# Self attention's probabilities made transposed from a second score product, instead of turned

## The chip, the cores and the metric

The kernel runs on one core of one Trainium2 chip. The metric is the device time of one execution in microseconds (us). A core has a matrix engine (TensorE, PE in the rows; its weight loads are PEld), a vector engine (VectorE, DVE), an activation engine (ScalarE, ACT), a general engine (GpSimd, POOL) and a queue that issues transfers (SyncE, SP). Each works through its own list in order; they wait for each other through semaphores. SBUF is the on-chip memory, PSUM the accumulator memory that TensorE writes.

## The reference

One decoder layer, 16 sequences of 64 tokens, 512 wide. Three blocks, each with a residual and a layer norm:

```
q, k, v = x @ Wq, x @ Wk, x @ Wv            # 32 query heads, 8 key heads of 16; rotary on q and k
scores  = einsum(qg, k) / sqrt(16), causal   # per sequence 64 x 64, four query heads share a key head
out     = einsum(softmax(scores), v) @ Wo
x = layernorm(x + out)
x = layernorm(x + linear_cross_attention(x, ctx))   # on x as 64 channels x 512 positions; softmax of q over a head's channels, of k over positions
x = layernorm(x + moe_ffn(x))                # 16 experts, top 4, one shared expert
```

## The kernel before

Two sequences (128 token rows) make a pair; there are 8 pairs. After the weights are split into fp16 pieces, `attention(0)` does the self attention of pair 0 alone. Then comes one loop of ten iterations (`walk`); iteration j does the cross attention of pair j (keys, then queries), the self attention of pair j+1 and what is left of pairs j-1 and j-2 (cross attention's end, the gate). Iterations 0 to 6 carry a self attention, 7 to 9 don't. Iterations 2 to 5 are a hardware loop of one body. The expert stage follows and is not touched.

An iteration has eight units u = 0..7. In each, one key tile goes through `k_product` (PE), `k_max` (DVE), `k_exp` (ACT), `k_turn` (PE), `k_out` (ACT), and query tiles through `q_product`, `q_max` and a subtraction (DVE), `q_exp` (ACT), `q_total` (DVE), `q_norm` (POOL), `q_turn` (PE), `q_tout` (ACT), each two or four units behind. Around these the self attention is laid out by hand, in the same units on every engine: u0 `qkv` (PE) and `rotate` (DVE); u1 `turn_qk` (PE, four transposes of the queries and one of the keys), `key_blocks` (DVE), `values` (ACT); u2 and u3 `scores` of the first and second sequence; u4 and u5 `turn_prob`; u6 `weigh_values`; u7 `out_proj` and, on DVE, `norm1_stats`. Pair j-1 has `k_contract` at the head of u1, `k_matrix` in u2, `final` in u4, `variance` in u5, `turn_x2` in u7; pair j-2 has `gate` in u0. The order of these calls in each engine's `iteration` is the order of execution.

A sequence's softmax before: `scores` (L346, with the causal mask added by a bf16 product, L345) gives 128 rows (two query heads by 64 tokens) by 1024 columns (two groups of eight key heads by 64 keys) in PSUM; `kbd` holds the keys in a block form of 8 blocks of 16 rows, so that one product of 128 rows serves all heads. DVE takes the maximum (L801), subtracts it into SBUF (L805), ACT takes the exponential (L577), DVE sums (L810) and inverts (L814), POOL multiplies (L988). PE turns the result in 16 transposes for both sequences (L364), ACT copies them to SBUF in four pieces (L587), PE multiplies by the values (L374), ACT copies the outputs (L594), PE projects (L382).

The second sequence's `scores` waits for the first's subtraction, since both use PSUM columns 0 to 1023.

Of the kernel before, what the change touches and what calls it, by code (L numbers as in the profile page):

```python
# [23 lines left out]
ALU = mybir.AluOpType  # L24
# [31 lines left out]
def decoder_layer(nc, d):  # L56
    ctx = ExitStack()
    with ctx:
# [24 lines left out]
        kmask = sb_pairs("kmask", [128, NHKV])  # L83
# [31 lines left out]
        kbd = sb_pairs("kbd", [128, 2, NHKV, S])  # L115
        prob = sb_pairs("prob", [128, 2, 16, S])
        amax = sb_pairs("amax", [128, 2, 16])
        asum = sb_pairs("asum", [128, 2, 16])
        arec = sb_pairs("arec", [128, 2, 16])
# [25 lines left out]
        mask_q_in = prob[:].rearrange("p b g m -> p (b g m)")[:, 0:128]  # L145
        mask_k_in = prob[:, 1, 0:NHKV, :]
# [34 lines left out]
        s_setv, s_setp, s_seta = sem("s_setv"), sem("s_setp"), sem("s_seta")  # L181
# [3 lines left out]
        s_amax, s_asub, s_aexp, s_asum, s_arec = (sem(n) for n in ("s_amax", "s_asub", "s_aexp", "s_asum", "s_arec"))  # L185
        s_anorm, s_pt, s_pts, s_pv, s_ot, s_wo = (sem(n) for n in ("s_anorm", "s_pt", "s_pts", "s_pv", "s_ot", "s_wo"))
# [17 lines left out]
        SETA, SETV, SETM = 3, 15, 10  # L204
# [29 lines left out]
        def k_runs(u, keys, prev):  # L234
# [3 lines left out]
                  ("onesbd", onesbd)]  # L238
        RAW = [("wo", wo), ("xw", xw_in), ("wv", wv_in), ("wout", wout_in), ("xvec", xvec),
               ("gw", gw_in), ("gbias", gbias), ("before", before)]  # L240

        with nc.Block() as block:
# [66 lines left out]
            def _(pe):  # L309
# [14 lines left out]
                def turn_qk(j):  # L324

                    pe.wait_ge(s_rope, 4 * j + 4)
                    if due(4 * j - 3):
                        pe.wait_ge(s_ln1, 4 * j - 3)
                    for r in range(REP):
                        pe.transpose(pa[:, 1024 + 128 * r:1152 + 128 * r],  # L330
                                     qk_cos[:, :, :, :].rearrange("p a b c -> p (a b c)")[:, 128 * r:128 * r + 128], ident[:])
                    pe.wait_ge(s_vbd, 4 * j + 4)
                    pe.transpose(pa[:, 768:896],
                                 qk_cos[:, :, :, :].rearrange("p a b c -> p (a b c)")[:, H:H + NKV], ident[:]).then_inc(s_qkt, 1)

                def scores(j, b):

                    if b == 0:
                        pe.wait_ge(s_qts, j + 1)
                        pe.wait_ge(s_kbd, j + 1)  # L340
                    else:
                        pe.wait_ge(s_asub, 2 * j + 1)
                    for rp in range(2):
                        out = pa[:, 512 * rp:512 * rp + 512]
                        pe.matmul(out, mask_q[:], mask_k[:].rearrange("p g m -> p (g m)"), start=True, stop=False)  # L345
                        mm = pe.matmul(out, q_t[:, b, 2 * rp:2 * rp + 2, :].rearrange("p r q -> p (r q)"),  # L346
                                       kbd[:, b].rearrange("p g m -> p (g m)"), start=False, stop=True)
                    mm.then_inc(s_sc, 1)

                PT_BANK = [1024, 0, 512, 1024]  # L350

                def turn_prob(j, t):

                    b, half = t // 2, t % 2
                    pe.wait_ge(s_anorm, 2 * j + b + 1)
                    if t == 1:
                        pe.wait_ge(s_asub, 2 * j + 2)
                    if t == 3:
                        pe.wait_ge(s_pts, 4 * j + 1)
                    for g in range(2):  # L360
                        gp = 2 * half + g
                        for rp in range(2):
                            lo = PT_BANK[t] + 256 * g + 128 * rp
                            mm = pe.transpose(pa[:, lo:lo + 128],  # L364
                                              prob[:, b, 8 * rp + 2 * gp:8 * rp + 2 * gp + 2, :].rearrange("p g m -> p (g m)"),
                                              ident[:])
                    mm.then_inc(s_pt, 1)

                def weigh_values(j):

                    for b in range(2):
                        pe.wait_ge(s_pts, 4 * j + 2 * b + 2)
                        for gp in range(4):
                            mm = pe.matmul(pa[32 * gp:32 * gp + 32, 256 * b:256 * b + 256],  # L374
                                           vbd[:, b, gp].rearrange("p g d -> p (g d)"), prob_t[:, b, gp, :],
                                           start=True, stop=True)
# [18 lines left out]
                def attention(j):  # L395
# [8 lines left out]
                    for t in range(4):  # L404
                        turn_prob(j, t)
                    weigh_values(j)
# [93 lines left out]
                def iteration(j, attend, keys, prev, older):  # L500
                    for u in range(8):
                        qj, qu = q_tile(j, u, 0)
                        tj, tu = q_tile(j, u, 2)
                        if prev and u == 1:
                            k_contract(j - 1)
# [4 lines left out]
                        if k_runs(u, keys, prev):  # L510
                            k_turn(*k_tile(j, u))
                        if q_runs(j, u, 0, keys, prev):
                            q_product(qj, qu)
                        if prev and u == 5:
# [6 lines left out]
                        if attend:  # L521
# [4 lines left out]
                            if u == 2:  # L526
                                scores(j + 1, 0)
                            if u == 3:
                                scores(j + 1, 1)
                            if u == 4:  # L530
                                turn_prob(j + 1, 0)
                                turn_prob(j + 1, 1)
                            if u == 5:
                                turn_prob(j + 1, 2)
                                turn_prob(j + 1, 3)
                            if u == 6:
                                weigh_values(j + 1)
                            if u == 7:
                                out_proj(j + 1)
                        if prev:  # L540
                            if u == 7:
                                turn_x2(j - 1)
# [7 lines left out]
            def _(act):  # L550
# [17 lines left out]
                def q_out(j):  # L568
                    act.wait_ge(s_qkt, j + 1)
                    if due(2 * j):  # L570
                        act.wait_ge(s_sc, 2 * j)
                    act.activation(q_t[:].rearrange("p b r q -> p r b q"),
                                   pa[:, 1024:1536].rearrange("p (r b q) -> p r b q", r=REP, b=2), ACT.Copy).then_inc(s_qts, 1)

                def a_exp(j, b):
                    act.wait_ge(s_asub, 2 * j + b + 1)
                    act.activation(prob[:, b], prob[:, b], ACT.Exp, scale=D ** -0.5).then_inc(s_aexp, 1)  # L577

                PT_BANK = [1024, 0, 512, 1024]

                def prob_out(j, t):
                    b, half = t // 2, t % 2
                    act.wait_ge(s_pt, 4 * j + t + 1)
                    if t == 0:
                        if due(j):
                            act.wait_ge(s_pv, j)
                    act.activation(prob_t[:, b, 2 * half:2 * half + 2, :].rearrange("p g c -> p (g c)"),  # L587
                                   pa[:, PT_BANK[t]:PT_BANK[t] + 512], ACT.Copy).then_inc(s_pts, 1)

                def o_out(j):  # L590
                    act.wait_ge(s_pv, j + 1)
                    if due(j):
                        act.wait_ge(s_wo, j)
                    act.activation(o_t[:].rearrange("p r b q -> p b r q"),  # L594
                                   pa[:, 0:512].rearrange("p (b r q) -> p b r q", r=REP, b=2), ACT.Copy).then_inc(s_ot, 1)
# [97 lines left out]
                def attention(j):  # L693
# [4 lines left out]
                    q_out(j)  # L698
                    a_exp(j, 0)
                    a_exp(j, 1)  # L700
                    for t in range(4):
                        prob_out(j, t)
                    o_out(j)
# [8 lines left out]
                def iteration(j, attend, keys, prev, older):  # L712
                    for u in range(8):
# [4 lines left out]
                        if attend and u == 7:  # L718
                            o_out(j + 1)
                        if attend and u == 2:  # L720
                            q_out(j + 1)
                        if q_runs(j, u, 2, keys, prev):
# [3 lines left out]
                        if prev:  # L726
                            if u == 1:
                                kx_out(j - 1)
# [4 lines left out]
                        if attend and u == 1:  # L733
                            values(j + 1)
# [8 lines left out]
                        if keys and prev:  # L743
                            if u == 0:
                                split_c(j, 1)
                                root1(j)
                            if u in (1, 2):
                                split_x1(j, u - 1)
# [3 lines left out]
                        if attend:  # L752
                            if u in (2, 3):
                                a_exp(j + 1, u - 2)
                            if u == 4:
                                prob_out(j + 1, 0)
                                prob_out(j + 1, 1)
                            if u == 5:
                                prob_out(j + 1, 2)
                                prob_out(j + 1, 3)  # L760
# [12 lines left out]
            def _(dve):  # L773
# [16 lines left out]
                def key_blocks(j):  # L790
                    dve.wait_ge(s_qkt, j + 1)
                    if due(2 * j):
                        dve.wait_ge(s_sc, 2 * j)
                    dve.tensor_tensor(kbd[:],  # L794
                                      pa[:, 768:896].rearrange("p (b m) -> p b m", b=2).unsqueeze(2).to_broadcast([128, 2, NHKV, S]),
                                      kmask[:].unsqueeze(1).unsqueeze(3).to_broadcast([128, 2, NHKV, S]), ALU.mult).then_inc(s_kbd, 1)

                def a_softmax(j, b):
                    sc = pa[:, 0:1024].rearrange("p (g m) -> p g m", m=S)
# [973 lines left out]
```

## Time and profile before

| | |
|---|---|
| median of 3 runs | 763.53 us (761.1 to 765.2) |
| the profiled execution | 765.58 us, its span 763.7 us |
| mean granted TensorE clock | 0.918 |
| busy in the span: PE, DVE, ACT, POOL | 589.4, 533.1, 434.6, 246.8 us |
| start and `attention(0)` | 0 to 57.8 us |
| iterations 0 to 9 | 57.8 to about 470 us |
| routing, experts, gather, last norm | 470 to 763.7 us |

Busy time is what an engine's instructions cover. Rows of TensorE end at a modelled time, somewhat after the next one may start, so the distance from one row's start to the next tells what a stream of them costs.

### The profile page before, as it was taken

The page shows a single profiled execution, that of the slowest core. Times are in us where ns is not written, and L with a number is a line of the kernel's source. Part 1 is how long each engine was busy: PE and PEld are TensorE (multiplying, and loading weights), DVE is VectorE, ACT ScalarE, POOL GpSimd, SP SyncE. Part 2 cuts the span into 40 slices and gives each one's busy share as a digit, 9 for nine tenths or more (in the row PEclk, how much of TensorE's full clock was granted, in tenths as well). Part 3 has the DMA queues.
Part 4 walks back from the last instruction along what each step waited for, and adds up shares of the span by engine and source line. Part 5 has one row for each costly group of instructions (what it writes and reads, how often), then busy time and mean ns, then how long its engine had stood idle before and what let it go on. Part 6 is the DMA issues. An engine that isn't in the chain of part 4 may idle for free. (4 is left out here: it accounts for less than half of the span.)

```text
span 763.7 us, 12841 instructions
## 1 busy us (share of the span) xinstructions
PE 589.4 (77%) x3976; PEld 370.8 (49%) x3984; DVE 533.1 (70%) x881; ACT 434.6 (57%) x838; POOL 246.8 (32%) x268
## 2 busy tenths in 40 slices
PE   3547788888888789888878572839999999999730
PEld 1224444444544445444434331328888888887310
DVE  4625878878787797887865725846777777775566
ACT  3133756657557575585654714136778787786132
POOL 1040434324244243343433210024323333320673
PEclk9878999999999999999998976768999999999955
DMA  8001010010100101065000200426999999994575
GB/s 269 0 1 55 2 56 0 16 42 15 55 0 27 41 14 35 20 207 179 15 0 28 85 14 19 166 97 225 306 321 333 329 321 329 329 314 129 162 228 179
DMA packets 31840, 94.77 MB, mean 124 GB/s; under 512 B 4993, under 2 KB 5633, under 8 KB 28097
## 3 DMA queue, kind: packets, MB, share of 16 engines
q1 hardware_dynamic: 25920, 75.77, 29.6%
q0 software_dynamic: 5888, 18.62, 7.8%
q8 instruction: 16, 0.26, 0.1%
q14 instruction: 16, 0.12, 0.1%
HBM read 73.66 MB, written 20.71 MB: 124 GB/s over the span
## 5 line engine op out<-in xcount | busy, mean ns | idle before, releaser
L994 POOL TENSOR_TENSOR q_e<-q_e,qrec 128x512 f32<-128x512 f32 x64 | 66.8, 1044 | 134.3 <-DVE qrec L855 132.5
L1601 DVE SCALAR_TENSOR_TENSOR w_l<-gu_raw,w_h 128x1024 f16<-128x1024 f32 x52 | 61.4, 1221 | 45.0 <-ACT w_h L1384 44.0
L1687 POOL DMA_INDIRECT xg<-x_rows,at_x x52 | 51.2, 984 | 43.3 <-POOL at_x L1684 43.3
L655 ACT ACTIVATE x_q<-px 128x512 f32<-128x512 f32 x64 | 37.8, 591 | 40.2 <-PE px L466 34.6
L647 ACT ACTIVATE q_e<-q_e 128x512 f32<-128x512 f32 x64 | 40.2, 629 | 27.4 <-DVE q_e L845 26.7
L466 PE MATMUL px<-ident,q_e 128*128 128x128 f32 x256 | 41.4, 286 | 17.2 <-POOL q_e L994 16.0
L627 ACT ACTIVATE k_e<-pk,kmx 128x512 f32<-128x512 f32 x64 | 43.8, 685 | 18.3 <-DVE kmx L836 18.0
L841 DVE TENSOR_REDUCE qmx<-px 128x8 f32<-128x512 f32 x64 | 43.7, 683 | 14.1 <-PE px L458 13.8
L1384 ACT ACTIVATE w_h<-gu_raw 128x1024 f16<-128x1024 f32 x52 | 51.8, 1046 | 0.0
L836 DVE TENSOR_REDUCE kmx<-pk 128x1 f32<-128x512 f32 x64 | 43.2, 675 | 9.7 <-PE pk L419 9.6
L988 POOL TENSOR_TENSOR prob<-prob,arec 128x1024 f32<-128x1024 f32 x16 | 30.4, 1902 | 58.5 <-DVE arec L814 58.5
L850 DVE TENSOR_REDUCE qsum<-q_e 128x8 f32<-128x512 f32 x64 | 42.9, 670 | 9.2 <-ACT q_e L647 9.2
L577 ACT ACTIVATE prob<-prob 128x1024 f32<-128x1024 f32 x16 | 16.9, 1057 | 56.1 <-DVE prob L805 56.1
L466 PEld LDWEIGHTS px<-ident,q_e 128*128 128x128 f32 x256 | 29.3, 143 | 40.1 <-POOL q_e L994 25.9
L1684 POOL COPY at_x<-ids 96x1 uint32 (+1 forms) x52 | 12.5, 240 | 109.0 <-PE pa L1287 73.2
L636 ACT ACTIVATE k_t<-pk 128x512 f32<-128x512 f32 x64 | 38.1, 595 | 14.6 <-PE pk L427 14.0
L845 DVE TENSOR_TENSOR q_e<-px,qmx 128x512 f32<-128x512 f32 x64 | 44.2, 691 | 2.9
L1710 POOL DMA_INDIRECT yg<-y_rows,slot_i x32 | 34.2, 1068 | 35.0 <-DMA y_rows<-ysb 25.6
L427 PE MATMUL pk<-ident,k_e 128*128 128x128 f32 x256 | 39.8, 280 | 0.0
L427 PEld LDWEIGHTS pk<-ident,k_e 128*128 128x128 f32 x256 | 33.1, 145 | 13.0 <-issue 1.4
L438 PE MATMUL pf<-k_t,ctxt_st 128*64 128x512 f32 x128 | 32.6, 655 | 8.3 <-ACT score L684 8.3
L346 PE MATMUL pa<-kbd,q_t 128*128 128x512 f32 x64 | 35.7, 642 | 2.6 <-DVE kbd L794 1.6
(233 smaller groups left out, 1558.1 us busy)
## 6 DMA issues: line engine op xcount, KB each, us to landing
gu_raw<-wgu_dram SPq DMA_DIRECT2D x26, 1024.0 KB, 6.2
dn_raw<-wdn_dram SPq DMA_DIRECT2D x26, 512.0 KB, 7.6
y_rows<-ysb SPq DMA_DIRECT2D x52, 192.0 KB, 7.3
y_rows<-zero SPq DMA_DIRECT2D x1, 6144.0 KB, 28.4
xt_st<-xt_dram SPq DMA_DIRECT2D x8, 256.0 KB, 2.6
ctx_st<-ctx_dram SPq DMA_DIRECT2D x8, 256.0 KB, 3.6
x_st<-x_dram SPq DMA_DIRECT2D x8, 256.0 KB, 2.9
ctxt_st<-ctxt_dram SPq DMA_DIRECT2D x8, 256.0 KB, 2.8
```

The lines of the kernel that those rows point to most:

```text
L427: mm = pe.transpose(pk[:, 512 + 128 * t:640 + 128 * t], k_e[:, u % 2, 128 * t:128 * t + 128], ident[:])
L466: mm = pe.transpose(px[:, 512 + 128 * t:640 + 128 * t], q_e[:, u % 2, 128 * t:128 * t + 128], ident[:])
L627: act.activation(k_e[:, u % 2, :], pk[:, 0:512], ACT.Exp, bias=kmx[:, u:u + 1], scale=-1.0, accum_out=ksum[:, dt, b:b + 1]).then_inc(s_kex ...
L647: act.activation(q_e[:, u % 2, :], q_e[:, u % 2, :], ACT.Exp, scale=1 / WS).then_inc(s_qexp, 1)
L836: dve.tensor_reduce(kmx[:, u:u + 1], pk[:, 0:512], AX.X, ALU.min).then_inc(s_kmax, 1)
L841: dve.tensor_reduce(qmx[:, u, :], q, AX.X, ALU.max).then_inc(s_qmax, 1)
L845: dve.tensor_tensor(q_e[:, u % 2, :].rearrange("p (h d) -> p h d", d=XD), q, qmx[:, u, :].unsqueeze(2).to_broadcast([128, XH, XD]), ALU.su ...
L850: dve.tensor_reduce(qsum[:, u, :], q_e[:, u % 2, :].rearrange("p (h d) -> p h d", d=XD), AX.X, ALU.add).then_inc(s_qsum, 1)
L994: pool.tensor_tensor(q, q, qrec[:, u, :].unsqueeze(2).to_broadcast([128, XH, XD]), ALU.mult).then_inc(s_qnorm, 1)
L1384: act.activation(w_h[:, s, lo:hi], gu_raw[:, s, lo:hi], ACT.Copy, scale=WS).then_inc(s_guh, 1)
L1601: dve.scalar_tensor_tensor(w_l[:, s, lo:hi], gu_raw[:, s, lo:hi], WS, w_h[:, s, lo:hi], ALU.mult, ALU.subtract).then_inc(s_gul, 1)
L1687: pool.indirect_dma_start(xg[0:LANES, q], None, x2_rows, bass.IndirectOffsetOnAxis(ap=at_x[0:LANES, q:q + 1], axis=0)).then_inc(s_ldx[q], 16)
```

## The change

- `scores` is now used only for the maxima. The keys are stored in 4 blocks (`kbd` half as large), so that rows 0 to 63 serve key heads 0 to 3 and rows 64 to 127 heads 4 to 7: two products of 64 rows and 256 columns, into different PSUM banks, stand in place of one of 128 rows and 512 columns. The mask products stay.
- DVE writes the negated maxima as two bf16 parts (`a_shift`), PE turns them with four small bf16 products (`turn_shift`), and ACT copies 64 partitions of them into `bias_t` (`shift_out`).
- `scores_t` computes the scores a second time, with keys on the partitions: per sequence four bf16 products of 256 columns that bring mask and negated maximum, and four fp32 products of 64 rows and 256 columns. ACT takes the exponential straight from PSUM into `prob_t` (`a_exp`).
- `weigh_values` has, beside the four products with the values, four with a block of ones, which give the sums. ACT turns the sums into reciprocals by Ln and Exp(-x) (`a_total`), and DVE multiplies outputs by them (`o_norm`), which replaces ACT's copy.
- Gone: subtraction, sums, reciprocal, POOL's product, 16 transposes and four copies.
- Units: `k_contract` from the head of u1 to behind `q_product`; `turn_x2` ahead of `out_proj`; `norm1` and `root1` into u0 ahead of `rotate` and `k_exp`; `values` and the first `split_x1` to ACT's head of u1; `weigh_values` in u6 ahead of `q_product`; `kx_out` to the end of u1.
- Three more constants are loaded, ahead of the raw weights; POOL casts them in `setup`.

```diff
 def scores(j, b):
-    pe.wait_ge(s_asub, 2 * j + 1)          # for b = 1
+    pe.wait_ge(s_amax, 2 * j + 1)
-    for rp in range(2):
-        pe.matmul(out, mask_q, mask_k, start=True, stop=False)
-        mm = pe.matmul(out, q_t[:, b, 2*rp:2*rp+2], kbd[:, b], start=False, stop=True)
+    for bank in range(2):
+        pe.matmul(pa[:, 512*bank:512*bank+512], mask_q, mask_k, start=True, stop=False)
+    for rp in range(2):
+        for half in range(2):
+            rows = slice(64 * half, 64 * half + 64)
+            mm = pe.matmul(out, q_t[rows, b, 2*rp:2*rp+2], kbd[rows, b], start=False, stop=(rp == 1))
+def turn_shift(j):
+    pe.wait_ge(s_shift, 2 * j + 2)
+    for b in range(2):
+        for rp in range(2):
+            mm = pe.matmul(pa[:, lo:lo + 128], shift[:, b, :, rp], identb, start=True, stop=True)
+def scores_t(j, b):
+    wait: s_bias (b = 0), s_aexp of the first sequence (b = 1)
+    for g in range(4):
+        pe.matmul(pa[:, 256*g:256*g+256], pick_g[:, g], bias_t[:, 256*b:256*b+256], start=(g % 2 == 0), stop=False)
+    for i in range(2):
+        for half in range(2):
+            g, rows = 2 * half + i, slice(64 * half, 64 * half + 64)
+            mm = pe.matmul(pa[:, 256*g:256*g+256], kbd[rows, b, 2*i:2*i+2], q_t[rows, b], start=False, stop=(i == 1))
-def turn_prob(j, t): ...                    # 16 transposes in all
 def weigh_values(j, b):
     for gp in range(4): vbd[:, b, gp] by prob_t[:, b, gp]
+    for gp in range(4): ones_gd by prob_t[:, b, gp]
 ACT
+def shift_out(j): bias_t[64:128] <- pa[64:128, 1024:1536], Copy       # head of u4
-    a_exp: prob <- prob                      # u2, u3
+    a_exp: prob_t <- pa[:, 0:1024], Exp      # u4, u5
+def a_total(j): arec <- Ln(sums); arec <- Exp(-arec)                  # u6, behind q_exp
-def prob_out(j, t): ... ; def o_out(j): ...
 DVE
-    a_softmax, a_total
+    a_max (u2, u3); a_shift (u3, two small operations)
+    o_norm: o_t <- pa * arec                 # u7, behind q_total, ahead of k_max
 POOL
-    a_norm(j + 1, b)                         # u3, u4
```

## Rows read from the trace of the kernel before

**Rows 1.** Stretches: length, busy PE, PEld, DVE, ACT, POOL, clock, DMA share, GB/s

```profile
179.57:228.91 49.34, 41.46 (x247) 22.70 (x248) 40.49 (x68) 31.75 (x69) 18.44 (x17) 1.00 0.09 27
327.60:377.00 49.40, 41.89 (x247) 22.92 (x249) 40.69 (x70) 32.18 (x70) 19.25 (x17) 1.00 0.48 149
520.00:706.00 186.00, 184.67 (x1732) 154.56 (x1729) 133.10 (x175) 141.76 (x226) 55.35 (x92) 1.00 0.88 300
```

**Rows 2.** TensorE's timeline, one iteration: start and length in us, line, idle before

```profile
184.52 0.38 PE L458 MATMUL px<-xwq_l,xs 128*128 128x512 f16 x1
184.83 1.07 PE L374 MATMUL pa<-prob_t,vbd 128*32 128x256 f32 x16
187.26 0.66 PE L466 MATMUL px<-ident,q_e 128*128 128x128 f32 x4 [1.36 <-POOL q_e L994]
189.78 3.70 PE L382 MATMUL pa<-wo,o_t 128*128 128x512 f32 x8 [0.56 <-ACT o_t L594]
...
193.76 0.60 PE L466 MATMUL px<-ident,q_e 128*128 128x128 f32 x4
...
195.49 1.03 PE L320 MATMUL pa<-wqkv_h,xt_h 128*128 128x512 f16 x4
...
200.53 3.65 PE L438 MATMUL pf<-k_t,ctxt_st 128*64 128x512 f32 x16 [0.59 <-ACT score L684]
...
207.64 0.33 PE L333 MATMUL pa<-ident,qk_cos 128*128 128x128 f32 x1 [1.13 <-ACT vbd L564]
...
210.90 0.39 PE L457 MATMUL px<-xwq_h,xs 128*128 128x512 f16 x1 [1.41 <-POOL xs L1021]
...
217.44 0.39 PE L345 MATMUL pa<-mask_k,mask_q 128*128 128x512 bf16 x1 [0.93 <-DVE prob L805]
...
218.53 0.38 PE L345 MATMUL pa<-mask_k,mask_q 128*128 128x512 bf16 x1
218.75 1.02 PE L346 MATMUL pa<-kbd,q_t 128*128 128x512 f32 x2
...
225.16 1.09 PE L364 MATMUL pa<-ident,prob 128*128 128x128 f32 x8
```

**Rows 3.** Groups of instructions by line: busy us, mean ns, idle before

```profile
L805 DVE TENSOR_TENSOR prob<-pa,amax 128x1024 f32<-128x1024 f32 x16 | 19.6, 1224 | 0.9
L810 DVE TENSOR_REDUCE asum<-prob 128x16 f32<-128x1024 f32 x16 | 19.3, 1205 | 0.0
L801 DVE TENSOR_REDUCE amax<-pa 128x16 f32<-128x1024 f32 x16 | 19.2, 1198 | 14.1 <-PE pa L346 14.1
L850 DVE TENSOR_REDUCE qsum<-q_e 128x8 f32<-128x512 f32 x64 | 42.9, 670 | 9.2 <-ACT q_e L647 9.2
L988 POOL TENSOR_TENSOR prob<-prob,arec 128x1024 f32<-128x1024 f32 x16 | 30.4, 1902 | 58.5 <-DVE arec L814 58.5
L587 ACT ACTIVATE prob_t<-pa 128x512 f32<-128x512 f32 x32 | 17.4, 587 | 4.4 <-PE pa L364 4.4
L668 ACT ACTIVATE ort<-pf,eps 128x512 f32<-128x512 f32 x8 | 5.6, 703 | 1.5 <-PE pf L481 1.5
```

**Rows 4.** Timeline of the start: a transfer's issue, the setup, the first attention

```profile
8.83 0.46 SPq L286 DMA_DIRECT2D before<-before_dram  x1
16.53 0.63 ACT L689 ACTIVATE xwq_h<-x_q 128x512 f16<-128x512 f32 x1 [6.02 <-DMA before<-before_dram]
24.47 1.92 PE L346 MATMUL pa<-kbd,q_t 128*128 128x512 f32 x2 [1.64 <-DVE kbd L794]
28.35 1.23 DVE L801 TENSOR_REDUCE amax<-pa 128x16 f32<-128x1024 f32 x1 [2.02 <-PE pa L346]
46.75 3.70 PE L382 MATMUL pa<-wo,o_t 128*128 128x512 f32 x8 [0.72 <-ACT o_t L594]
```

**Rows 5.** Timeline of TensorE in iterations 7 and 8

```profile
396.15 5.35 PE L438 MATMUL pf<-k_t,ctxt_st 128*64 128x512 f32 x16 [3.08 <-ACT score L684]
407.36 0.61 PE L457 MATMUL px<-xwq_h,xs 128*128 128x512 f16 x1 [1.52 <-POOL xs L1021]
```

More of the change, by code:

```diff
@@ L369, in weigh_values @@
[L369 to L376, printed above, removed]
+                        for half in range(2):
+                            rows = slice(64 * half, 64 * half + 64)
+                            out = pa[:, 512 * half:512 * half + 512].rearrange("p (i r m) -> p r i m", i=4, r=2)[:, rp]
+                            mm = pe.matmul(out, q_t[rows, b, 2 * rp:2 * rp + 2, :].rearrange("p r q -> p (r q)"),
+                                           kbd[rows, b].rearrange("p i m -> p (i m)"), start=False, stop=(rp == 1))
@@ new lines, in weigh_values @@
+                def weigh_values(j, b):
+                    lo = 1024 - 1024 * b
+                    pe.wait_ge(s_aexp, 2 * j + b + 1)
+                    for gp in range(4):
+                        pe.matmul(pa[32 * gp:32 * gp + 32, lo:lo + 256],
+                                  vbd[:, b, gp].rearrange("p g d -> p (g d)"), prob_t[:, b, gp, :], start=True, stop=True)
+                    for gp in range(4):
+                        mm = pe.matmul(pa[32 * gp:32 * gp + 32, lo + 256:lo + 512], ones_gd[:], prob_t[:, b, gp, :],
+                                       start=True, stop=True)
@@ L403, in attention @@
                     scores(j, 1)
-                    for t in range(4):
-                        turn_prob(j, t)
-                    weigh_values(j)
+                    pe.wait_ge(s_setg, SETG)
+                    turn_shift(j)
+                    for b in range(2):
+                        scores_t(j, b)
+                    for b in range(2):
+                        weigh_values(j, b)
                     out_proj(j)
@@ L511, in iteration @@
                             k_turn(*k_tile(j, u))
+                        if attend and u == 6:
+                            weigh_values(j + 1, 0)
+                            weigh_values(j + 1, 1)
                         if q_runs(j, u, 0, keys, prev):
                             q_product(qj, qu)
+                        if attend and u == 4:
+                            turn_shift(j + 1)
+                        if prev and u == 1:
+                            k_contract(j - 1)
+                        if prev and u == 7:
+                            turn_x2(j - 1)
                         if prev and u == 5:
@@ L732, in iteration @@
                                 root2(j - 1)
-                        if attend and u == 1:
-                            values(j + 1)
+                        if keys and prev and u == 0:
+                            root1(j)
                         if keys:
@@ L745, in iteration @@
                                 split_c(j, 1)
-                                root1(j)
-                            if u in (1, 2):
-                                split_x1(j, u - 1)
+                            if u == 2:
+                                split_x1(j, 1)
+                        if prev and u == 1:
+                            kx_out(j - 1)
                         if prev:
@@ L929, in attention @@
                     for b in range(2):
-                        a_softmax(j, b)
-                    for b in range(2):
-                        a_total(j, b)
+                        a_max(j, b)
+                    a_shift(j)
+                    o_norm(j)
                     norm1_stats(j)
@@ L955, in iteration @@
                             norm2(j - 1)
+                        if u == 0 and prev and keys:
+                            norm1(j)
                         if attend:
@@ L1734, in layouts @@
     mask_q, mask_k = (np.concatenate([m, np.zeros_like(m)], 0) for m in (mask_q, mask_k))
+    pick_g = np.zeros((128, 4, 2, S), np.float32)
+    for gp in range(4):
+        for half in range(2):
+            pick_g[0:S, gp, half] = np.eye(S)
+            pick_g[[64 + 2 * gp + half, 96 + 2 * gp + half], gp, half] = 1
+    pick_g = pick_g.reshape(128, 4, 128)
+    bias_t = np.where(q[:, None] > q[None, :], np.float32(NEG), np.float32(0))[:, None, :].repeat(2 * REP, 1).reshape(S, 512)
+    bias_t = np.concatenate([bias_t, np.zeros_like(bias_t)], 0)
     wg, wu, wd = (np.concatenate([i["L0_ffn_S" + n][None], i["L0_ffn_W" + n]], 0) for n in "gud")
```

224 lines of the change are left out of this document (104 added, 120 removed).

## The prediction

> **What bounds the kernel now.** I read the table of stretches first. From 130 to 377 us five iterations of the pair loop take 49.3 to 49.4 us each; [rows 1] has the second and the last. In one of them TensorE is busy for 41.46 us, VectorE 40.49, ScalarE 31.75, GpSimd 18.44, at full clock. No engine is full, and no transfer matters: the DMA share is 0.09, and where it is 0.48 the iteration is only 0.06 longer. The experts' 186 us (TensorE 184.67 busy) are not touched.
>
> Then TensorE's timeline, since an iteration can be split without a remainder: its length is what TensorE issues plus what it waits. The idle time is 49.34 - 41.46 = 7.9 us in 12 waits. A row's end is modelled: L345's row is 0.38 long, yet the next starts 0.22 later [rows 2], so behind each wait hide about 0.17 more. The waits are 7.9 + 12 x 0.17 = 9.9 us, the issue 39.4. The largest waits are shown in [rows 2]: 1.41 for GpSimd's `xs`, 1.36 for GpSimd's `q_e`, 1.13 for ScalarE's `vbd`, 0.93 for the subtraction between the two `scores`, 0.59 for the gate's score, 0.56 for `o_t`. Most are waits for the vector engines, where the change takes work away. The reader is to see there that TensorE is the engine to account by, and that a fifth of its time is waiting for others.
>
> **What TensorE issues, per iteration.** Prices from [rows 2]: 0.22 for a 16-bit product of 512 columns (218.53 to 218.75); L346's two records are one fp32 product of 512 columns, 1.02 less the 0.17 tail, so 0.85; a 256-column one is half, 0.43. The eight transposes of L364 cost 1.09 - 0.17 = 0.92; the eight value products 0.9 (L374). L374 starts 0.31 behind L458 where a stream has 0.22, so a change of the array's division costs 0.09.
> - Transposes gone: -1.84.
> - `scores`: before 2 x (0.43 + 1.71) = 4.3. After, the same mask products, and the four 64-row products cost 1.71 a sequence one after another, or 0.86 if the two row halves work side by side.
> - `scores_t`: new; 2 x (0.43 for four bf16 products of 256 columns + 1.71 or 0.86).
> - Sums by ones: +0.9, as the values. `turn_shift`: four times 128 bf16 columns, +0.22.
> - Eight changes of division around four blocks: +0.7.
>
> Side by side: -1.84 - 1.7 + 2.58 + 0.9 + 0.22 + 0.7 = +0.9 us. One after another: +4.3 us. No row has two row halves. The nearest is L438 [rows 2]: 16 records of 512 fp32 columns onto two column halves in turn take 3.65 us, where 16 x 0.43 = 6.9 would be serial. So halves do run side by side when the calls alternate, and here they alternate too, into different banks. I take +0.9 and keep +4.3 for the range; nothing cheaper than 0.86 is possible with two halves.
>
> The Trainium skill (TensorEngine Tiling (Array Packing), Overview and Key Properties) says that a contraction of up to 64 rows gains up to two times by row tiling, and that a change of tiling mode drains the array. L374's 0.09 is the only trace of a drain here; no run here shows row tiles. By the first rule the sum is the one taken; by a drain as long as a whole product's tail (0.17, not 0.09) it is 0.6 us worse per iteration.
>
> **What it waits, per iteration.** VectorE loses two subtractions (1224 ns), two sums (1205) and their reciprocals, and gains two tiny operations and one product of 512 columns (some 0.7): about -4.4 us. GpSimd loses 2 x 1.90. ScalarE loses four copies of 587 and an output copy, and gains a copy, an Ln (703, as L668) and an Exp: about -1 [rows 3]. None of this counts by itself; it ends the waits:
> - `q_e` (1.36): GpSimd's product no longer stands ahead of `q_norm`, nor the sums ahead of `q_total`.
> - `xs` (1.41): `norm1` runs in u0 ahead of `rotate` (3.2 us of VectorE), `split_x1` at ScalarE's head of u1, so `xs` is ready a unit early.
> - `vbd` (1.13): `values` is no longer behind two copies and `kx_out`; `turn_qk` stands behind 3.4 us of `k_contract`.
> - Gate's score (0.59): four calls (1.73, from 193.76 to 195.49 [rows 2]) now stand between the gate and `k_contract`.
> - Between the `scores` (0.93): one VectorE operation, 1.2, in place of two, 2.4; TensorE has 1.73 in between.
> - `o_t` and the small ones move or go.
>
> New waits, walked through with the same prices and 0.2 from engine to engine:
> - u4, `turn_shift`: from the first maximum's end VectorE has `q_total` 0.9 (670 ns and a reciprocal), `k_max` 0.6, `q_max` 1.3, the second maximum 1.2, the shift 0.5: 4.5. TensorE has 1.3 + 1.73 and starts 0.3 later: waits 1.3. Queued behind it are `final` (3.4) and `scores_t`; ScalarE's `shift_out` stands at the head of u4, ahead of `q_tout`, `k_out` and `k_exp`. They are late, but the next `k_product` stands behind `final`, which hides it. Without that cover it would be about 2 more.
> - u6, `k_product`: `root_o` (1.3) and `k_exp` (0.8) follow `variance`, TensorE has `scores_t` and one turn: waits 0.7.
> - u6, `weigh_values` for the second exponential, behind `q_exp` on ScalarE: 0.8.
> - u7, `turn_x2` for `norm2`: 0.3.
> - u7, `out_proj`: from `q_product`'s end, `q_max` 1.3, `q_exp`, Ln and Exp 0.65 each, `o_norm` 0.7 and five hand-overs make 4.5; TensorE has 1.73 + 0.44 and that wait: waits 2.3. `norm1_stats` and the next `root1` are as late, but `norm1` has u0's `qkv` (3.9, 195.49 to 199.4) as cover.
>
> Sum 5.4 in place of 9.9. New length 49.34 + 0.9 - 9.9 + 5.4 = 45.7: 3.6 us less. For the waits I keep 3.5 to 8 as bounds: with 8 the gain is 1.0, with 3.5 it is 5.5.
>
> **Outside the steady iterations.** Iterations 1 to 6 have all this: 6 x 3.6 = 22. Iteration 0 has the chain but not pair j-1; there the same walk gives 2 less, with 0 and 3 as bounds. Iterations 7 and 8 have only the new order: `k_contract` waited 3.08 in iteration 7, `xs` 1.52 [rows 5]; the four calls go under the first and `split_x1` is early: 3.5 less, between 1 and 5. `attention(0)` is a serial chain: first score product to output projection 24.47 to 46.75 = 22.3 us, at partly half clock (a score block 24.3 to 28.35 is 4.1) [rows 4]. After: four blocks of 2.6, two maxima 2.5, shift, its turn and copy 1.8, two exponentials 2.1, sums and values 2.5, Ln, Exp, product 2.1: 21.4; with serial blocks 27.4. Three more constants at 0.46 on SP's queue stand ahead of the raw weights, whose last transfer releases the setup casts (16.53), and the rotation stands behind those: +1.4. Together +0.5, or +6.5. GpSimd's three casts lie in its idle time.
>
> Sum against the profiled execution: 765.6 - 22 - 2 - 3.5 + 0.5 = 738.6. The median shown is 2 below that execution: 736.6, so 737.
>
> **Rivals.**
> 1. *The row halves don't run side by side*: the change then doesn't do what it says on TensorE. +4.3 issue, but 1.2 of the new waits vanish behind it: 49.34 + 4.3 - 9.9 + 4.2 = 47.9, 1.4 less; iteration 0 even, iterations 7 and 8 -3.5, start +6.5: 758. For it: no row shows it. Against: the column halves.
> 2. *The waits only change place* (the other side): the chain maxima, turn, copy, second scores, two exponentials in sequence, sums, Ln, Exp, product, projection has more hand-overs than the one it replaces, and all stand in TensorE's order. It decides from 9.0 us of waits left per iteration (5.6 with serial halves). With 9.9 left: 6 x 0.9 and 0.5, and no other gain: 769; with serial halves 6 x 4.3 + 6.5: 796. For it: ScalarE's `k_exp` behind `shift_out`, the 4.5 us chain in u7. Against: VectorE is relieved by 4.4 of 40.5, and the named waits have clear causes.
> 3. *Only half of the waits' gain* (7.7 left): 49.34 + 0.9 - 2.2, 1.3 less: 763.5 - 8 - 3 = 753 or so.
>
> **How the numbers follow.** Forecast 0.60, range of its own 725 to 746 (waits 3.5 to 6.5, the start and iteration 0 at their bounds); rival 1 0.17, rival 3 0.13, rival 2 0.10. Range 723 to 759: it leaves out rival 2 and the worse part of rival 1. A measurement of this kernel can tell about 0.5% from no change (759.7 to 767.3). Faster: 0.60 + 0.12 of rival 1 + 0.11 of rival 3 = 0.83; within 0.5%: 0.07; slower: 0.10.
>
> **What would show it.** In the new trace: the `scores` block of four fp32 products lasts about 0.9 us and starts its halves nearly together, or 1.7; the iteration is 45 to 46.5 us; the waits of L333, L457, L438 and the second mask product are gone, and TensorE's longest waits are for `o_norm` and `turn_shift`; VectorE is busy about 36 of 45.7, GpSimd under 15. The prediction is wrong if TensorE's waits per iteration stay above 8 us, if the 64-row products are serial, or if `k_product` waits for `k_exp` in u4.

## The result and the profile after

The changed kernel takes 730.15 us (median of 4 runs, 725.81 to 731.99), the kernel before 763.27 (4 runs): a ratio of 0.9559 [0.9507, 0.9611]. The forecast was 737, with a range of 723 to 759. The profiled execution has a span of 730.0 us where it was 763.7.

The page's first part of the changed kernel, the busy time of each engine, its share of the span and its instructions:

```profile
PE 592.9 (81%) x4272; PEld 374.3 (51%) x4272; DVE 494.4 (68%) x858; ACT 427.6 (59%) x822; POOL 217.2 (30%) x255
```

TensorE is busy for 3.5 us more than before, VectorE for 38.7 and GpSimd for 29.6 us less. Since the time fell by 33 us while TensorE's work grew, it came out of TensorE's waits.

The table of stretches of the changed kernel (columns as in [rows 1]): a steady iteration, iterations 7 and 8 from gate to gate, and the experts.

```profile
186.18:231.47 45.29, 42.18 (x285) 23.38 (x284) 35.47 (x64) 30.97 (x67) 14.66 (x14) 1.00 0.09 29
367.96:409.93 41.97, 30.51 (x165) 16.26 (x165) 26.66 (x51) 24.75 (x53) 12.34 (x12) 0.88 0.15 51
409.93:436.33 26.40, 16.22 (x84) 6.96 (x85) 9.47 (x19) 7.61 (x15) 4.29 (x5) 0.78 0.03 10
486.20:672.20 186.00, 184.69 (x1739) 155.21 (x1738) 133.99 (x176) 141.83 (x226) 55.78 (x93) 1.00 0.88 299
```

The iteration is 4.05 us shorter [rows 1]. TensorE's idle time in it falls from 7.88 to 3.11, its busy time rises by 0.72. The experts are as before.

TensorE's timeline of that iteration (start, length, line, idle before; it answers to [rows 2]):

```profile
192.34 3.65 PE L456 MATMUL pf<-k_t,ctxt_st 128*64 128x512 f32 x16
...
196.42 0.27 PE L337 MATMUL pa<-ident,qk_cos 128*128 128x128 f32 x1
...
198.31 0.38 PE L475 MATMUL px<-xwq_h,xs 128*128 128x512 f16 x1
...
199.86 0.61 PE L348 MATMUL pa<-mask_k,mask_q 128*128 128x512 bf16 x2
200.39 1.14 PE L354 MATMUL pa<-kbd,q_t 64*128 64x256 f32 x8
201.46 0.66 PE L484 MATMUL px<-ident,q_e 128*128 128x128 f32 x4
...
203.25 0.59 PE L348 MATMUL pa<-mask_k,mask_q 128*128 128x512 bf16 x2
...
207.25 0.40 PE L364 MATMUL pa<-identb,shift 128*128 128x128 bf16 x4 [0.40 <-DVE shift L827]
...
218.70 0.39 PE L436 MATMUL pk<-cs,xwk_h 128*128 128x512 f16 x1 [0.58 <-ACT k_e L640]
...
219.67 0.64 PE L387 MATMUL pa<-prob_t,vbd 128*32 128x256 f32 x8
...
221.54 0.39 PE L475 MATMUL px<-xwq_h,xs 128*128 128x512 f16 x1
...
222.54 0.66 PE L484 MATMUL px<-ident,q_e 128*128 128x128 f32 x4 [0.39 <-POOL q_e L1017]
...
226.19 3.70 PE L397 MATMUL pa<-wo,o_t 128*128 128x512 f32 x8 [1.26 <-DVE o_t L833]
```

The reader should see three things. `k_contract` (L456) starts with no wait, and the waits for `vbd` (L337 at 196.42), for `xs` (L475 at 198.31) and ahead of the second `scores` (L348 at 203.25) are gone. One block of four half-row products takes 1.07 us, from 200.39 to 201.46. The largest wait left is `out_proj`'s 1.26 for `o_norm` (L833); with 0.58, 0.40, 0.39, 0.29 and 0.17 it makes 3.09 in six waits.

The groups by line of the operations that came in (busy, mean ns, idle before; beside [rows 3]): the exponential, the copy of the shift, the two steps of the reciprocals, the product on the outputs.

```profile
L598 ACT ACTIVATE prob_t<-pa 128x1024 f32<-128x1024 f32 x16 | 16.2, 1012 | 6.3 <-PE pa L379 6.3
...
L833 DVE TENSOR_TENSOR o_t<-pa,arec 128x512 f32<-128x512 f32 x8 | 5.5, 692 | 14.7 <-ACT arec L608 14.7
...
L608 ACT ACTIVATE arec<-arec 128x512 f32<-128x512 f32 x8 | 5.0, 630 | 0.3
L592 ACT ACTIVATE bias_t<-pa 64x512 bf16<-64x512 f32 x8 | 4.7, 592 | 17.9 <-PE pa L364 17.9
L606 ACT ACTIVATE arec<-pa 128x512 f32<-128x512 f32 x8 | 4.7, 582 | 2.1 <-PE pa L390 2.1
```

They are as short as the prediction took them (0.65 for each step, 0.7 for the product). In all VectorE sits idle for 14.7 us ahead of its eight products, until the reciprocals are there.

The start of the changed kernel in the timeline (as [rows 4]):

```profile
10.01 0.44 SPq L292 DMA_DIRECT2D before<-before_dram  x1
...
16.75 0.63 ACT L702 ACTIVATE xwq_h<-x_q 128x512 f16<-128x512 f32 x1 [6.43 <-DMA before<-before_dram]
...
24.52 1.13 PE L354 MATMUL pa<-kbd,q_t 64*128 64x256 f32 x8
...
45.01 5.40 PE L397 MATMUL pa<-wo,o_t 128*128 128x512 f32 x8 [2.12 <-DVE o_t L833]
...
57.73 1.86 PE L326 MATMUL pa<-wqkv_h,xt_h 128*128 128x512 f16 x4 [6.90 <-issue]
```

The chain of `attention(0)` is 1.8 us shorter, but the projection at its end then takes 5.40 instead of 3.70. The loop starts at 57.73, where it started at 57.78. So this part gave nothing in this execution; in a second one of the same kernel, which is told below, the loop starts at 55.41.

Where the time came from, by the starts of `qkv` and of the gates on TensorE in both profiled executions: start 0.05; iteration 0 1.85; iterations 1 to 6 (to the gate of iteration 7) 22.66; gate to gate 2.63 and 5.38; the rest 1.1. The sum is 33.7, the whole difference of the spans.

### The profile page after: what moved, and what is told of

Its sections match the earlier page's. It is cut to its first block and busy times, and to the rows that moved or that the text cites. A ratio compares the mean times of both kernels' runs of the same rounds, so it can differ in the third digit from the quotient of the medians.

```text
span 730.0 us, 13334 instructions
## 1 busy us (share of the span) xinstructions
PE 592.9 (81%) x4272; PEld 374.3 (51%) x4272; DVE 494.4 (68%) x858; ACT 427.6 (59%) x822; POOL 217.2 (30%) x255
## 5 line engine op out<-in xcount | busy, mean ns | idle before, releaser
L1037 POOL TENSOR_TENSOR cs<-ctx_st,cs 64x512 f16<-64x512 f32 x16 | 18.4, 1153 | 75.8 <-ACT cs L622 56.1
L397 PE MATMUL pa<-wo,o_t 128*128 128x512 f32 x64 | 31.3, 635 | 11.8 <-DVE o_t L833 11.8
L1409 ACT ACTIVATE xg_h<-pa 128x384 f16<-128x384 f32 x52 | 22.8, 489 | 26.6 <-PE pa L1306 26.6
L1638 DVE SCALAR_TENSOR_TENSOR w_l<-dn_raw,w_h 128x1024 f16<-128x1024 f32 x26 | 31.7, 1219 | 1.9 <-ACT w_h L1406 1.9
```

## The experiments

The first theory was the prediction's: VectorE's and GpSimd's relief by the new softmax ends TensorE's waits, and the moved calls end a few more. The rival was that the order of the calls does it all.

**Only the moved calls** on the kernel before. The softmax is the old one, and `weigh_values` stays behind `q_product` in u6; its earlier place is counted with the new softmax.

```
 PE   u1: k_contract behind q_product; u7: turn_x2 ahead of out_proj
 ACT  u0: root1 ahead of k_exp; u1: values, split_x1(0) at the head, kx_out at the end
 DVE  u0: norm1 ahead of rotate
```

> The kernel before with the moved calls alone (k_contract, turn_x2, norm1, root1, values, split_x1, kx_out); its softmax is the old one. Theory (both halves of the change end different waits of TensorE): the waits for xs (1.41), vbd (1.13) and the gate's score (0.59) go, at most 3.6 us an iteration with their tails, but VectorE keeps its 40.5 us, so about 2 us an iteration stay: 6 x 2 and 8 in iterations 7 to 9, some 745 us, iteration about 47.3. Rival (the order does all, the second score product is a wash): about 731, iteration 45.3. Rival (the order does nothing in the loop, the vector engines set it): 756, iteration 49.3.

Measured: 733.22 us, ratio 0.9611 [0.9582, 0.9641]. A stretch and two waits of this kernel:

```profile
234.92:280.55 45.63, 41.06 (x248) 22.49 (x248) 39.79 (x67) 31.68 (x69) 18.43 (x16) 1.00 0.08 29
```

```profile
253.59 0.39 PE L345 MATMUL pa<-mask_k,mask_q 128*128 128x512 bf16 x1 [0.93 <-DVE prob L807]
...
272.75 0.65 PE L466 MATMUL px<-ident,q_e 128*128 128x128 f32 x4 [1.36 <-POOL q_e L996]
```

VectorE is busy for 39.79 us, 0.7 less than before, and the iteration is 3.71 us shorter. The four waits that ended are 0.59, 1.13, 1.41 and 0.56, together 3.69; with them go four of the 0.17 behind a wait, and a new wait of 0.29 for `k_e` comes in u2. The waits that the old softmax makes, 0.93 and 1.36, stand. The rival was right.

**Only the new softmax**: the changed kernel with these calls put back.

> The kernel after with these calls put back where they stood before. Theory: what the vector engines lost is worth the rest, about 2 us an iteration, and iterations 7 to 9 are as before: 763 - 12 - 2 = 748 or so, iteration about 47.3, and TensorE waits again for xs, vbd and the gate's score, about 1 us each. Rival (the order does all): 763 or more, since TensorE issues 1.7 us more an iteration. Rival (the new softmax does all): 738, iteration 45.5.

Measured: 757.98 us, 0.9932 [0.991, 0.9954], iteration 49.06. Of its timeline:

```profile
247.13 3.65 PE L456 MATMUL pf<-k_t,ctxt_st 128*64 128x512 f32 x16 [0.64 <-ACT score L697]
...
254.24 0.33 PE L337 MATMUL pa<-ident,qk_cos 128*128 128x128 f32 x1 [1.13 <-ACT vbd L578]
...
257.49 0.39 PE L475 MATMUL px<-xwq_h,xs 128*128 128x512 f16 x1 [1.41 <-POOL xs L1041]
```

VectorE has 4.3 us less to do here, and the three waits are as long as before. They were never due to its load. The four kernels in one table, iteration and median:

| | calls as before | calls moved |
|---|---|---|
| old softmax | 49.34, 763.3 | 45.63, 733.2 |
| new softmax | 49.06, 758.0 | 45.29, 730.2 |

In the iteration the order is worth 3.7 to 3.8 us, the new softmax 0.3. That 0.3 is what is left over: TensorE issues about 1.8 us more for the new softmax, as the account below finds, so it ends about 2.1 us of waits. In the whole time the two kernels with the calls moved differ by 3 us of the medians, and the intervals of their ratios (0.9582 to 0.9641 and 0.9507 to 0.9611) overlap; what the new softmax gives beside the new order is read from the iteration alone.

**One moved call alone**, on the kernel before: `norm1` and `root1` in u0 and the first `split_x1` at ScalarE's head of u1, so that `xs` is early.

> The kernel before with one group of moves alone: norm1 and root1 into u0, the first split_x1 to ScalarE's head of u1. Theory (the waits in TensorE's list add up, each move ends its own): the wait for xs (1.41 and the 0.17 behind it) goes and nothing else, iteration 49.34 - 1.6 = 47.8. Rival (the wait moves on to the next one in the list, for vbd or between the scores): 49.2.

Measured: 755.84 us (one run), iteration 47.76, 1.58 less. Only the wait of 1.41 is gone; 1.41 and the tail of 0.17 are 1.58. This wait was a price of its own, tail included.

**Full rows**: the changed kernel with `kbd` of 8 blocks again, so that each product of 64 rows is one of 128.

```
-kbd[128, 2, 4, S]            matmul(out, q_t[rows, b, ..], kbd[rows, b], ..)
+kbd[128, 2, 8, S]            matmul(out, q_t[:, b, ..], kbd[:, b, 4*half:4*half+4], ..)
```

> The kernel after, with the keys in 8 blocks of 16 rows as before and each score product on all 128 rows: the same number of products and columns, no row halves; key_blocks on VectorE is twice as wide (+0.5 us, beside k_contract). Theory (the halves run side by side): each of the four blocks of an iteration costs 1.71 instead of about 0.95, +3 us of issue, of which about 1 falls into waits for the shift and k_exp: +2 us an iteration, and the serial start at half clock +6: 730 + 12 + 2 + 5 = 749, iteration about 47.4. Rival (the waits swallow it): 735, iteration 45.5.

Measured: 732.91 us, 0.9614 [0.9575, 0.9653], iteration 45.95. A block of it:

```profile
250.58 0.38 PE L348 MATMUL pa<-mask_k,mask_q 128*128 128x512 bf16 x1 [0.16 <-issue]
250.79 1.89 PE L354 MATMUL pa<-kbd,q_t 128*128 128x256 f32 x8
252.52 0.60 PE L484 MATMUL px<-ident,q_e 128*128 128x128 f32 x4
```

A block takes 1.73 us, so the halves save 0.66 each. They lose about 0.1 again at the two masks ahead, which take 0.53 (199.86 to 200.39) where two bf16 products of 512 columns otherwise take 0.44. Four blocks would so make some 2.2 us less issue, but the iteration differs by 0.66 only: with full rows the waits for `shift` (0.40) and `k_e` (0.58) vanish behind the longer products, and the wait of 1.26 stays. The price of rival 1 was too high for this reason.

**The halves one after the other**: both products of rows 0 to 63, then both of rows 64 to 127.

```
-for rp in range(2):  for half in range(2):
+for half in range(2):  for rp in range(2):
```

> The kernel after, with the two products of the lower row half first and then the two of the upper one, in scores and scores_t: same products, other order. In the kernel after a block of four takes 1.07 us from its first start to the next call's, on full rows 1.73. Theory (the halves overlap only where calls of different halves follow each other): only the two in the middle overlap, about 1.5 us a block; the iteration grows by less than 4 x 0.4, since half of that falls into waits: 45.3 to 46.3. Rival (the array sorts it out itself, or the weight loads set the pace): 1.07, iteration 45.3.

Measured: 729.39 us (one run), iteration 45.31. The block:

```profile
202.30 1.14 PE L354 MATMUL pa<-kbd,q_t 64*128 64x256 f32 x8
203.38 0.66 PE L484 MATMUL px<-ident,q_e 128*128 128x128 f32 x4
```

It takes 1.08 us. The prediction argued from L438 that the halves run side by side when the calls alternate; here they need not alternate.

**VectorE's relief given back**: four more products of 1024 columns on VectorE in each iteration, whose results nothing reads (one in u2, two in u3, one in u4).

> The kernel after, with VectorE's old load put back as useless work: four products of 1024 columns per iteration (1.22 us each, one in u2 behind the first maximum, two in u3 behind the shift, one in u4), whose result nobody reads. Theory (VectorE's load never set the iteration; TensorE's list and its waits do): VectorE some 40.4 busy, the iteration grows by less than 1 us, to at most 46.3. Rival (the relief of VectorE is what the second score product buys): +3 to +5, 48 to 50.

Measured: 743.37 us (one run), iteration 47.22, VectorE busy 40.85. The products of u3 and u4 take about 1.2 us each, the one of u2 takes 2.00 (the last section has more on it); these 5.6 us of work cost 1.92. It shows as one new wait, in u4:

```profile
215.18 0.66 PE L485 MATMUL px<-ident,q_e 128*128 128x128 f32 x4 [1.82 <-POOL q_e L1020]
```

The result lies between the two expectations: about 3.7 of the 5.6 us went into idle time of VectorE, and 1.9 came out at one `q_e`. So the relief that the new softmax gives VectorE is worth less than half of its length at these places.

**The reciprocals earlier**: the changed kernel with `a_total` ahead of `q_exp` in u6 and `o_norm` ahead of `q_total` in u7.

```
 ACT  u6: k_exp
+         a_total
          q_exp
-         a_total
 DVE  u7:
+         o_norm
          q_total
-         o_norm
```

> The kernel after, with Ln and Exp of the sums ahead of q_exp on ScalarE in u6 and o_norm ahead of q_total on VectorE in u7. Theory (TensorE's largest wait, 1.26 us for o_norm, stands on the chain q_max, q_exp, Ln, Exp, q_total, o_norm): it falls to about 0, 1.2 us an iteration, 7 iterations: 722, iteration about 44.1. Rival (the query chain that is put back becomes the wait, for q_e): no change, 730.

Measured: 715.73 us (713.65 to 720.19), 0.9399 [0.9355, 0.9443]. This beats both kernels. Its stretches, and the projection:

```profile
225.31:269.44 44.13, 42.02 (x282) 23.29 (x284) 35.49 (x64) 30.86 (x68) 14.65 (x14) 1.00 0.09 30
357.88:396.20 38.32, 25.74 (x165) 13.90 (x165) 26.47 (x51) 24.63 (x53) 12.35 (x12) 1.00 0.17 56
396.20:419.80 23.60, 13.44 (x84) 6.27 (x85) 9.34 (x19) 7.51 (x15) 4.29 (x5) 0.86 0.03 11
```

```profile
263.90 3.69 PE L397 MATMUL pa<-wo,o_t 128*128 128x512 f32 x8
```

The wait of 1.26 is gone and the iteration 1.16 shorter, six times 7.0; iteration 0 gives 2.1. With its 0.17 the wait would give 1.43; from `out_proj`'s start to the iteration's end it is now 5.54 us instead of 5.28, which takes most of the difference back. Another 6.4 us, though, stand in iterations 7 and 8, whose calls are the same in both kernels: 38.32 and 23.60 at a granted clock of 1.00 and 0.86, where the changed kernel has 41.97 and 26.40 at 0.88 and 0.78. That part comes by the clock and not by the calls. The profiled execution is the fastest of this kernel and the slowest of the changed one; the medians are 14.4 us apart, the spans 18.3.

**The changed kernel once more**, for this spread.

> The kernel after, unchanged, once more, for the clock in iterations 8 and 9, where it was 0.88 and 0.78 (gate to gate 41.97 and 26.40 us) while the kernel with the totals first, whose calls there are the same, had 1.00 and 0.86 (38.32 and 23.60). Theory (the clock falls there by how the waits happen to lie, not by the program): the two stretches come out otherwise than 68.4 us in sum, some 62 to 70, with the clock, and the steady iteration is 45.29 again. Rival (the kernel's own): 68.4 again.

Measured: 725.88 us, iteration 45.30, iterations 7 and 8 in 41.96 (clock 0.88) and 23.61 (0.87), 65.6 in sum and not 68.4. Iteration 7 is as before; iteration 8 of the same program differs by 2.8 us with its clock, so differences of a few us between medians are read from the iteration instead.

The next question was whether every wait on TensorE's list is such a price. Two kernels put other work of TensorE into a wait.

**`q_turn` of u7 behind `k_product` and `k_turn`**, in the kernel with only the moved calls, to fill the wait of 1.36 for `q_e`:

> The old softmax with the new order (e1_order_only, iteration 45.63 us), and in u7 q_turn stands behind k_product and k_turn on TensorE, so that GpSimd's q_e has their time before it is asked for. Theory that each ended wait is taken from the length: the wait of 1.36 us goes or falls below 0.3, the iteration is 44.3 to 44.7, the time 722 to 728, so that the old softmax is as fast as the changed kernel or faster. Rival, that the wait moves on to the next instruction of TensorE (out_proj for o_t, or the turn in u0): 45.4 to 45.8 and 731 to 735.

Measured: 732.93 us, 0.9582 [0.9547, 0.9617], iteration 45.62. In u7:

```profile
273.17 0.39 PE L418 MATMUL pk<-cs,xwk_h 128*128 128x512 f16 x1 [1.71 <-ACT k_e L628]
```

**`q_product` of u6 ahead of `k_product`**, in the kernel with the reciprocals earlier, to fill the wait of 0.58 for `k_e`:

> e4_totals_first (iteration 44.13 us) with q_product ahead of k_product in u6, where k_product waits 0.58 us for k_exp. Theory that the wait is filled: it goes, the iteration is 43.5 to 43.8, the time 710 to 714. Rival, that q_max then comes ahead of work on VectorE that was wanted sooner, or that the wait shows again in u7: 44.0 to 44.3 and 714 to 718.

Measured: 719.59 us, 0.9406 [0.9369, 0.9442], iteration 44.15. The rivals were right in both. In the second the waits of 0.58 and 0.39 became 0.15 and 0.94. VectorE's timeline in u6 and u7 of this kernel shows why:

```profile
258.92 0.75 DVE L899 SCALAR_TENSOR_TENSOR y<-oc,xvec,ort 128x512 f32<-128x512 f32 x1 [1.46 <-ACT ort L685]
...
261.38 0.65 DVE L873 TENSOR_REDUCE qsum<-q_e 128x8 f32<-128x512 f32 x1
...
262.23 0.69 DVE L859 TENSOR_REDUCE kmx<-pk 128x1 f32<-128x512 f32 x1
...
264.92 0.69 DVE L835 TENSOR_TENSOR o_t<-pa,arec 128x512 f32<-128x512 f32 x1 [0.22 <-ACT arec L610]
```

From `root_o`'s end at 258.9 VectorE has no idle time over 0.22 us until `o_norm`, and `q_total`, `k_max` and `o_norm`, which release TensorE's `q_turn`, `k_product` and `out_proj`, all stand in this list behind `norm2_stats`. A call moved on TensorE does not make the list shorter. Two kernels tested that from VectorE's side.

**`root_o` behind `q_exp`, and `norm2_stats` behind `q_total`**, in the kernel with the reciprocals earlier:

> e4_totals_first (iteration 44.13 us) with root_o behind q_exp in u5 on ScalarE, and on VectorE norm2_stats behind q_total of u6 in place of ahead of it, so that k_exp, q_exp and q_total use the time in which VectorE waits for root_o. Theory that TensorE's waits in u6 and u7 come from VectorE's list behind root_o (norm2_stats, k_max, q_max with its subtraction, norm2, o_norm, some 5.6 us without a gap): the waits for k_e (0.58) and q_e (0.39) go, the list starts about 0.45 later in total, and out_proj waits 0.9 to 1.5 for o_norm instead: iteration 44.1 to 44.6, 715 to 722. Rival, that each wait is a price of its own: the two go and nothing takes their place: 43.0 to 43.3, 706 to 711.

Measured: 726.07 us, 0.9508 [0.9477, 0.9539], iteration 45.14, 1.01 longer. Its TensorE and its VectorE, from the timeline:

```profile
221.35 0.39 PE L436 MATMUL pk<-cs,xwk_h 128*128 128x512 f16 x1 [1.71 <-ACT k_e L640]
```

```profile
216.67 1.35 DVE L897 SCALAR_TENSOR_TENSOR y<-oc,xvec,ort 128x512 f32<-128x512 f32 x1 [0.32 <-ACT ort L683]
```

Both waits went and one of 1.71 came, as the theory said, but at `k_product` of u7 and not at `out_proj`, and both the length and the time are above their ranges (44.1 to 44.6, 715 to 722). `k_max` of u6 starts 7.42 us behind `variance` (212.37 to 219.79), where it was 6.41 (254.05 to 260.46): `root_o` is 1.2 later, the list's first operation takes 1.35 in place of 0.75, and `q_total` with its reciprocal, 0.85, no longer stands between. The 1.01 is the whole loss of the iteration.

**The list shortened**: two operations of `norm2_stats` on 16 of 512 columns, in the kernel with `q_product` early. This leaves out the residual and the statistics of the rest; the routing of the experts follows from other numbers, so that only the iteration can be compared, not the whole time.

> e10_q_product_early (iteration 44.15 us) with two of the four operations of norm2_stats on 16 of 512 columns, which leaves out the residual of 496 columns and most of the statistics and takes 1.0 to 1.2 us out of VectorE's list behind root_o. Theory that this list sets what TensorE waits for in u7: q_turn's wait for q_e (0.94) goes or falls below 0.2, iteration 43.0 to 43.4, time 711 to 716. Rival, that the wait has another source (GpSimd, ScalarE's a_total, hand-overs): 44.0 to 44.2, time 717 to 721.

Measured: iteration 43.50, 0.65 less. The whole takes 731.37 us (one run); the 711 to 716 expected did not think of the routing: behind the gate of iteration 9 this kernel takes 310.1 us, the one it is made from 293.5. `q_turn` starts without the wait of 0.94:

```profile
216.54 0.66 PE L484 MATMUL px<-ident,q_e 128*128 128x128 f32 x4
217.24 0.39 PE L436 MATMUL pk<-cs,xwk_h 128*128 128x512 f16 x1
...
219.12 1.13 PE L397 MATMUL pa<-wo,o_t 128*128 128x512 f32 x2
```

The direction is the theory's; the length is 0.1 above its range, since gaps of 0.26 ahead of `k_product` (216.54 and 0.44, to 217.24) and 0.13 ahead of `out_proj` took part of it.

## Why the prediction was right, point by point

- **TensorE as the engine to account by**: right. Issue and waits, with 0.17 behind each wait, gave the 1.58 of the single wait exactly. After: 3.09 and 6 x 0.17 make 4.1 of waits, so the issue is 45.29 - 4.1 = 41.2. The method is good to a few tenths: of the 12 waits before, the 0.16 ahead of L346 at 212.68 is the place of a mask product whose record the trace lacks, and gaps of up to 0.2 that the modelled ends hide are in no list.
- **Issue +0.9**: it was +1.8 (39.4 to 41.2), the step that failed. The term is the block of 64-row products, 0.86 forecast; the four blocks take 1.07, 1.12, 1.07 and 1.06, together 0.88 more than 4 x 0.86. The halves do run side by side, but 1.6 times as fast as full rows and not twice. The Trainium skill (TensorEngine Tiling (Array Packing), Overview) gives up to two times for two row tiles; 1.73 against 1.07 us shows how much of that a block of four 256-column fp32 products got. The changes of division came out near their 0.7: about 0.1 more at each of the four pairs of masks, and 0.06 more at the turn behind each block (0.49 in place of 0.43).
- **The waits that end**: `xs`, `vbd`, the gate's score and the second mask's are gone as named; `q_e` in u7 fell from 1.36 to 0.39. But the reason given first, that these are waits for the vector engines, where the change takes work away, failed for most of them: with the old softmax and only the order changed four of them end, with only the new softmax three of these stay.
- **The new waits, 5.4**: 4.1 in all. `out_proj` waits 1.26 (2.3 forecast), `turn_shift` 0.40 (1.3), `k_product` 0.58 (0.7); `weigh_values` and `turn_x2` do not wait at all. The walks took 0.2 for each hand-over from engine to engine, a term that no row shows for most pairs; in the trace most are 0.03 to 0.13 (the reciprocals end at 225.41 and the product on the outputs starts at 225.45), and the walk to `out_proj` has five of them. And the blocks that cover a wait are longer than assumed, the second `scores` with its masks 1.65 instead of 1.3. So the error in the issue (0.9 too low) and that in the waits (1.3 too high) nearly cancelled: 45.29 against 45.7. That the forecast of the iteration is so close is luck.
- **The steady iterations**: 22.7 against 22. **Iteration 0**: 1.85 against 2.
- **Iterations 7 and 8**: 8.0 against 3.5, the largest miss in us, and outside its bounds of 1 and 5. The waits of [rows 5] are gone as forecast. With the moved calls alone the two are 39.15 and 25.30 long at 0.96 and 0.83, so part of such a difference is the clock (0.85 and 0.77 before). How much of the 8.0 is clock was not separated.
- **The start, +0.5**: -0.05. The constants cost 0.2 (first cast 16.53 to 16.75), not 1.4; the issue on the queue is 1.2 later, but the cast is hardly so. The chain is 20.5, not 21.4, and its gain went into the projection at a lower clock (0.69 from 45.0 to 50.5, where it was 1.00).
- **Rivals.** The halves ran side by side, so rival 1 fell. Its price was wrong too: with full rows, the same 1.7 us for a block, the iteration is 45.95 and the time 732.9, not 47.9 and 758, because the waits for `shift` and `k_e` vanish behind the longer products and the masks cost less. Rival 2 fell: 4.1 us of waits are left, not over 9. Its mechanism exists in u6 and u7, where moved calls did only change the place of a wait. Rival 3 fell with 4.1 against 7.7.
- **What would show it**: GpSimd under 15 (14.66), VectorE about 36 (35.47), iteration 45 to 46.5 (45.29) and the longest wait `o_norm` came true. The second longest is `k_e`'s 0.58 in u6, not `turn_shift`'s, and the block is 1.07, not 0.9.

## What to carry to other kernels

An iteration of several engines that work through fixed lists is accounted for on its fullest engine as issue plus waits, and each wait is traced to the instruction on the other engine's list that is late. An earlier place on that list ended a wait at its full price (1.41 and 0.17 gave 1.58) or most of it (1.26 gave 1.16); where the list ran without a gap, a move on the waiting engine only changed the wait's name (0.58 and 0.39 became 0.15 and 0.94). Before new arithmetic is credited with a gain, its reordering should be run alone: here it gave 30 of the 33 us. And a stretch whose calls are the same in two kernels shows a difference that the calls did not make; here it went with the granted clock.

## What the runs showed that was not expected

- The clock after a wait. In iteration 7's `final` (L493), right behind the same wait of 2.46 us for `q_e`, the changed kernel's granted clock is 0.69 from 387.96 to 391.96 and the sixteen records take 4.87 us; in the kernel with the reciprocals earlier they take 3.65 at 1.00. The two levels are 1.2 and 2.4 GHz. What TensorE did ahead of that wait is the same list of calls, but not at the same clock: `q_turn` behind the gate's wait of 1.39 us takes 1.10 us in the changed kernel (at 369.91) and 0.66 in the other (at 359.83). Why it falls in one and not in the other stays open. It is not the chance of one execution: iteration 7 is 41.97, 41.96 and 41.95 us long in the changed kernel's two traces and in the one with the halves in turn.
- Two halves of 64 rows gain the same whichever order the calls have (1.07 and 1.08 us for a block).
- VectorE's product of three operands (L897) took 1.35 us in the steady iterations of the kernel with `root_o` behind `q_exp`, when GpSimd's product of 1.04 us (216.43 to 217.47) ran beside it for 0.80. It took 0.75 in the kernels where none did: it is 1.35 or 1.36 at seven places of that kernel, each beside such a product, and 0.75 at the other 105 in all 14 traces, none of them beside one. The useless product of u2 took 2.00 instead of 1.22 where GpSimd's `xs` ran beside it for 0.93 (210.93 to 212.09). No kernel was made to test this by itself. The Trainium skill (GPSIMD Engine Reference, Specifications) says that GpSimd shares its SBUF interfaces with VectorE, with contention where VectorE's instruction has two SBUF inputs, as this one has; the two durations agree with it.
